# A recurrence with a routed expert layer: 16-bit row parts written once per token, and tiles loaded by transposing DMAs

**Profile.** The page is one execution under the profiler, slowest core; times in us unless marked ns, Lnnn a source line. Parts: engine busy times, 40 slices in busy tenths (PEclk is TensorE's granted clock), DMA queues, the critical chain, the costliest instruction groups (busy, mean ns, idle before and its releaser), DMA issues.

```text
span 505.2 us, 14513 instructions
## 1 busy us (share of the span) xinstructions
PE 421.4 (83%) x5001; PEld 371.0 (73%) x5001; DVE 261.3 (52%) x1162; ACT 214.4 (42%) x595; POOL 154.3 (31%) x246
## 2 busy tenths in 40 slices
PE   4665594478669999999999999999989799999960
PEld 3453483358449989999997999989879788888850
DVE  5677767776444664444578645654755133111231
ACT  2333452244335545555654455554444333343410
POOL 4001010012741007201650476500027773000752
PEclk9999995559558999999999999999999979999995
DMA  5689510000130012211231124221012343221241
GB/s 185 199 227 292 165 42 1 0 1 8 47 94 24 23 38 66 86 44 40 68 102 38 47 67 122 75 61 38 23 28 87 100 112 108 64 58 39 74 111 31
DMA packets 57950, 38.33 MB, mean 76 GB/s; under 512 B 3444, under 2 KB 54424, under 8 KB 57883
## 3 DMA queue, kind: packets, MB, share of 16 engines
q1 hardware_dynamic: 53498, 28.48, 19.7%
q0 software_dynamic: 4096, 8.40, 5.6%
q10 hardware_dynamic: 288, 0.52, 0.3%
HBM read 18.12 MB, written 19.27 MB: 74 GB/s over the span
## 4 chain that ended last, share of the span: by engine, by line
PE 61%; DVE 13%; POOL 8%; issue 8%; ACT 7%; DMA 2%; POOLq 0%; SPq 0%; ACTq 0%; DVEq 0%
PE eo_ps L926 20%; PE gate_ps L831 7%; POOL x_sorted L456 7%; PE z_ps L910 6%; PE z_ps L907 6%; PE z_ps L912 5%; PE z_ps L911 5%; PE gate_ps L791 4%; PE turn_ps L880 2%; ACT gates L502 2%; DVE uv L756 2%; PE eo_ps L924 2%; ACT tanh_c L511 2%; DVE gates L759 2%; DVE h_a L764 1%
## 5 line engine op out<-in xcount | busy, mean ns | idle before, releaser
L926 PE MATMUL eo_ps<-w,h 128*128 (+1 forms) x1048 | 150.7, 288 | 0.0
L926 PEld LDWEIGHTS eo_ps<-w,h 128*128 128x128 f32 x1048 | 129.5, 194 | 2.2 <-issue 0.2
L497 ACT ACTIVATE h<-z_ps,z_unit 128x512 f32<-128x512 f32 x131 | 89.4, 683 | 66.9 <-PE z_ps L912 66.1
L912 PE MATMUL z_ps<-x_hi,w 128*128 128x128 f16 x524 | 103.3, 225 | 0.0
L910 PE MATMUL z_ps<-x_hi,w 128*128 128x128 f16 x524 | 103.1, 226 | 0.0
L911 PE MATMUL z_ps<-x_lo,w 128*128 128x128 f16 x524 | 102.2, 224 | 0.0
L502 ACT ACTIVATE gates<-gate_ps,unit 128x128 f32<-128x128 f32 x128 | 47.0, 367 | 92.1 <-PE gate_ps L831 87.7
L831 PEld LDWEIGHTS gate_ps<-h_a,wh_parts 128*128 128x128 f16 x1016 | 41.9, 100 | 57.8 <-DVE h_a L764 55.5
L831 PE MATMUL gate_ps<-h_a,wh_parts 128*128 128x32 f16 x1016 | 47.0, 181 | 44.3 <-DVE h_a L764 44.3
L468 POOL DMA_INDIRECT got<-eo_sorted,place x64 | 61.0, 953 | 73.3 <-DMA eo_sorted<-eo_sb 51.3
L444 POOL TENSOR_TENSOR sum_eps<-sum_sq,eps_rms 128x1 f32<-128x1 f32 x32 | 6.8, 212 | 245.5 <-ACT square L508 245.5
(11 more groups left out here) (148 smaller groups left out, 549.2 us busy)
## 6 DMA issues: line engine op xcount, KB each, us to landing
x_in<-x_sorted SPq DMA_DIRECT2D x21, 256.0 KB, 4.0
eo_sorted<-eo_sb SPq DMA_DIRECT2D x21, 256.0 KB, 2.5
x_sorted<-zeros SPq DMA_DIRECT2D x3, 1472.0 KB, 12.1
x_all<-in_x_dram SPq DMA_DIRECT2D x32, 64.0 KB
w_raw<-in_L_ffn_ew_dram SPq DMA_DIRECT2D x2, 1024.0 KB, 7.5
w<-in_L_ffn_ew_dram SPq DMA_DIRECT2D x4, 512.0 KB, 7.1
out_dram<-x_all SPq DMA_DIRECT2D x32, 64.0 KB
x_sorted<-zeros SPq DMA_DIRECT2D x1, 1216.0 KB, 11.3
```

Source lines behind the costliest of these rows:

```text
L497: nc.scalar.activation(h[u % H_SLOTS][:, :], z_ps[u % 2][:, :], ACT.Relu, scale=z_unit[:, 0:1]).then_inc(s_relu, 1)
L912: last = nc.tensor.matmul(out_k, w1[:, 1, k, e, :], x_hi[q.i % 2][:, cols], start=False, stop=(k == KT - 1), skip_group_check=True)
L926: last = nc.tensor.matmul(eo, h[u % H_SLOTS][:, k * 128:(k + 1) * 128], w2[:, k, e, :], start=False, stop=(k == KT - 1), skip_group_check= ...
```

**Timings so far.**

- median of 3 runs: 506.9 us
- the profiled execution: its time, its span: 506.93 us, 505.2 us
- TensorE matmul busy: 421.4 us, 83%
- VectorE, ScalarE, GpSimd busy: 261.3, 214.4, 154.3 us
- chain that ended last: TensorE, VectorE, GpSimd, issue, ScalarE, DMA: 61, 13, 8, 8, 7, 2%
- mean granted TensorE clock: 0.914
- units of layer 1 evicted (`relu`): 131, 683 ns each

**Task.**

```python
# x (32, 128, 128); an LSTM over 128 steps gives hs; then a feed-forward layer with 8 experts, top 2, and a shared expert
a = xw_t + prev_h @ Wh                       # per step, 32 rows; gates i, f, o, g
next_c = sigmoid(f) * prev_c + sigmoid(i) * tanh(g)
next_h = sigmoid(o) * tanh(next_c)
normed = hs * rsqrt(mean(hs ** 2) + 1e-08) * norm_weight          # 4096 tokens of 128
shared = relu(normed @ sw1 + sb1) @ sw2 + sb2                     # 128 -> 512 -> 128
probs = sigmoid(normed @ router_w.T); scores, idx = top_k(probs, 2)
w = scores / (sum(scores) + 1e-06)
routed = sum over the 2 chosen experts of w * (relu(normed @ ew1[e] + eb1[e]) @ ew2[e] + eb2[e])
out = x + shared + routed
```

**Patch.** The normed row of a token is now scaled and split into a high and a low fp16 part once, as its group leaves PSUM (`x_row` holds both parts, 512 bytes a row as before), by ScalarE and VectorE, and rows are scattered in that form. Shared rows are stored to a DRAM tensor `x_rows`. Every quad, routed or shared, is loaded by one transposing DMA from DRAM into `x_parts`, which layer 1 reads directly; `turn`, `quad_hi` and `quad_lo` are gone. There are three `x_parts` buffers, and a load waits until layer 1 has read the quad three before. The bank that held the turned tiles becomes a third bank for layer 1 (`z_ps`). The plan has no turn steps: a quad's load begins 2 steps ahead of its first unit at the earliest, and a shared quad is ready four steps later than its turn was. The scale `X_SCALE` is moved into the constants that follow (not shown), and two setup transposes use other banks (not shown).

```diff
-XR_SLOTS, EO_SLOTS, G_SLOTS, H_SLOTS = 3, 2, 4, 3
+XT_SLOTS, EO_SLOTS, G_SLOTS, H_SLOTS, Z_SLOTS = 3, 2, 4, 3, 3
...
-        quads = [Quad(GS * QU * (q + 1) + 2, None, QU * q, QU) for q in range(G // QU)]
+        quads = [Quad(max(GS * QU * (q + 1) + 4, W1_AT + 4), None, QU * q, QU) for q in range(G // QU)]
...
-            ready = self.count[c] + CHUNKS[c] + 3
+            ready = self.count[c] + CHUNKS[c] + 1
...
-            q.turn = max(q.ready, free - 2, last + 2)
-            last = q.turn
-            self.turn_at[q.turn] = q
-            first = max(q.turn + 2, free)
+            first = max(q.ready, free)
             q.unit0 = n
             for j in range(q.units):
                 self.unit_at[first + j] = (q, j)
                 self.second_at[first + j + 1] = (q, j)
             n += q.units
-            free = first + q.units
+            q.first_at, free = first, first + q.units
             q.out = free + 1
             self.out_at[q.out] = q
+            begin = q.begin
+            if i >= XT_SLOTS:
+                begin = max(begin, quads[i - XT_SLOTS].first_at + quads[i - XT_SLOTS].units)
+            self.load.setdefault(begin, []).append(q)
...
+            self.keep[GS * (q.first + q.units) + 2] = q
...
-        x_row = sb("x_row", [128, G, D])
+        x_row = sb("x_row", [128, G, 2, D], F16)
...
-        x_in = [sb(f"x_in{i}", [128, QU, D]) for i in range(XR_SLOTS)]
-        x_hi = [sb(f"x_hi{i}", [128, QU * 128], F16) for i in range(2)]
-        x_lo = [sb(f"x_lo{i}", [128, QU * 128], F16) for i in range(2)]
+        x_parts = [sb(f"x_parts{i}", [128, 2, QU * 128], F16) for i in range(XT_SLOTS)]
...
-        z_ps = [ps(f"z_ps{i}") for i in range(2)]
+        z_ps = [ps(f"z_ps{i}") for i in range(Z_SLOTS)]
         eo_ps = [ps(f"eo_ps{i}") for i in range(2)]
-        turn_ps = ps("turn_ps")
...
-        x_sorted = [nc.dram_tensor(f"x_sorted{i}", (tiles(i) * 128, D), F32, kind="Internal").ap() for i in range(NC)]
+        x_sorted = [nc.dram_tensor(f"x_sorted{i}", (tiles(i) * 128, 2 * D), F16, kind="Internal").ap() for i in range(NC)]
+        x_rows = nc.dram_tensor("x_rows", (G * 128, 2 * D), F16, kind="Internal").ap()
...
+                if s in PLAN.keep:
+                    q = PLAN.keep[s]
+                    sp.wait_ge(s_misc_read, MISC.of("rows", q.first + q.units - 1) + 1)
+                    sp.dma_start(x_rows[q.first * 128:(q.first + q.units) * 128, :].rearrange("(u p) d -> p u d", p=128),
+                                 x_row[:, q.first:q.first + q.units, :, :].rearrange("p u k d -> p u (k d)")).then_inc(s_saved[q.s], 16)
                 for q in PLAN.load.get(s, []):
-                    sp.wait_ge(s_scatter[q.chunk], 32 * CHUNKS[q.chunk])
-                    if q.r >= XR_SLOTS:
-                        sp.wait_ge(s_turned, PLAN.routed[q.r - XR_SLOTS].i + 1)
+                    if q.shared:
+                        sp.wait_ge(s_saved[q.s], 16)
+                    else:
+                        sp.wait_ge(s_scatter[q.chunk], 32 * CHUNKS[q.chunk])
+                    if q.i >= XT_SLOTS:
+                        p = PLAN.quads[q.i - XT_SLOTS]
+                        sp.wait_ge(s_z, p.unit0 + p.units)
                     rows = slice(q.first * 128, (q.first + q.units) * 128)
-                    sp.dma_start(x_in[q.r % XR_SLOTS][:, 0:q.units, :],
-                                 x_sorted[q.chunk][rows, :].rearrange("(u p) d -> p u d", p=128)).then_inc(s_x_in[q.r % XR_SLOTS], 16)
+                    source = x_rows if q.shared else x_sorted[q.chunk]
+                    sp.dma_start_transpose(x_parts[q.i % XT_SLOTS][:, :, 0:q.units * 128], source[rows, :]).then_inc(s_parts[q.i % XT_SLOTS], 16)
...
-                                                    x_row[:, g, :], None).then_inc(s_scatter[c], 16)
+                                                    x_row[:, g, :, :].rearrange("p k d -> p (k d)"), None).then_inc(s_scatter[c], 16)
...
-            def quad_hi(q):
-                act.wait_ge(s_turned, q.i + 1)
-                nc.scalar.activation(x_hi[q.i % 2][:, 0:q.units * 128], turn_ps[:, 0:q.units * 128], ACT.Copy, scale=X_SCALE).then_inc(s_hi, 1)
...
-                nc.scalar.activation(h[u % H_SLOTS][:, :], z_ps[u % 2][:, :], ACT.Relu, scale=z_unit[:, 0:1]).then_inc(s_relu, 1)
+                nc.scalar.activation(h[u % H_SLOTS][:, :], z_ps[u % Z_SLOTS][:, :], ACT.Relu, scale=z_unit[:, 0:1]).then_inc(s_relu, 1)
...
-                if s - 1 in PLAN.turn_at:
-                    quad_hi(PLAN.turn_at[s - 1])
+                g = turns_rows(s - 1)
+                if g is not None:
+                    act.wait_ge(s_rms, g + 1)
+                    act.wait_ge(s_raw, g + 1)
+                    nc.scalar.mul(x_row[:, g, 0, :], misc_ps[:, 0:D], rms[:, g:g + 1]).then_inc(s_hi, 1)
                 if s in PLAN.unit_at:
                     relu(*PLAN.unit_at[s])
                 g = turns_rows(s - 1)
                 if g is not None:
-                    act.wait_ge(s_rms, g + 1)
-                    act.wait_ge(s_raw, g + 1)
-                    nc.scalar.mul(x_row[:, g, :], misc_ps[:, 0:D], rms[:, g:g + 1]).then_inc(s_misc_read, 1)
...
-            def quad_lo(q):
-                dve.wait_ge(s_hi, q.i + 1)
-                width = q.units * 128
-                nc.vector.scalar_tensor_tensor(x_lo[q.i % 2][:, 0:width], turn_ps[:, 0:width], X_SCALE, x_hi[q.i % 2][:, 0:width],
-                                               ALU.mult, ALU.subtract).then_inc(s_lo, 1)
...
-                if s - 1 in PLAN.turn_at:
-                    quad_lo(PLAN.turn_at[s - 1])
+                g = turns_rows(s - 1)
+                if g is not None:
+                    dve.wait_ge(s_hi, g + 1)
+                    nc.vector.scalar_tensor_tensor(x_row[:, g, 1, :], misc_ps[:, 0:D], rms[:, g:g + 1], x_row[:, g, 0, :],
+                                                   ALU.mult, ALU.subtract).then_inc(s_misc_read, 1)
...
-            def turn(q):
-                source = x_row[:, q.first:q.first + q.units, :] if q.shared else x_in[q.r % XR_SLOTS]
-                wait(pe, s_lo, q.i)
-                if q.i == 0:
-                    pe.wait_ge(s_w1_unit, 1)
-                if q.shared:
-                    pe.wait_ge(s_misc_read, MISC.of("rows", q.first + q.units - 1) + 1)
-                else:
-                    slot = q.r % XR_SLOTS
-                    pe.wait_ge(s_x_in[slot], 16 * PLAN.loads_before(slot, q.r + 1))
-                for j in range(q.units):
-                    last = nc.tensor.transpose(turn_ps[:, j * 128:(j + 1) * 128], source[:, j, :], ident[:, :])
-                last.then_inc(s_turned, 1)
-                if not q.shared:
-                    pe.wait_ge(s_experts, q.chunk + 1)
-                    packed[q.i] = nc.tensor.value_load(experts[0:1, q.word:q.word + 1], min_val=0, max_val=8 ** QU - 1)
...
-                    pe.wait_ge(s_lo, q.i + 1)
+                    slot = q.i % XT_SLOTS
+                    pe.wait_ge(s_parts[slot], 16 * PLAN.loads_before(slot, q.i + 1))
+                    if not q.shared:
+                        pe.wait_ge(s_experts, q.chunk + 1)
+                        packed[q.i] = nc.tensor.value_load(experts[0:1, q.word:q.word + 1], min_val=0, max_val=8 ** QU - 1)
                 if u == 0:
+                    pe.wait_ge(s_w1_unit, W1_UNITS)
                     pe.wait_ge(s_w1_lo, 1)
                     pe.wait_ge(s_bias, BIAS_SHARED)
                 if not q.shared and q.r == 0 and j == 0:
                     pe.wait_ge(s_w1_lo, X)
                     pe.wait_ge(s_bias, BIAS_ALL)
-                wait(pe, s_relu, u - 1)
+                wait(pe, s_relu, u - Z_SLOTS + 1)
                 e = expert_of(q, j)
                 live[u] = e
-                z, cols = z_ps[u % 2], slice(j * 128, (j + 1) * 128)
+                parts = x_parts[q.i % XT_SLOTS]
+                z, cols = z_ps[u % Z_SLOTS], slice(j * 128, (j + 1) * 128)
                 nc.tensor.matmul(z[:, :], bias[:, e, :], picks[:, :, :].rearrange("p k c -> p (k c)"), start=True, stop=False, skip_group_check=True)
                 for k in range(KT):
                     out_k = z[:, k * 128:(k + 1) * 128]
-                    nc.tensor.matmul(out_k, w1[:, 0, k, e, :], x_hi[q.i % 2][:, cols], start=False, stop=False, skip_group_check=True)
-                    nc.tensor.matmul(out_k, w1[:, 0, k, e, :], x_lo[q.i % 2][:, cols], start=False, stop=False, skip_group_check=True)
-                    last = nc.tensor.matmul(out_k, w1[:, 1, k, e, :], x_hi[q.i % 2][:, cols], start=False, stop=(k == KT - 1), skip_group_check=True)
+                    nc.tensor.matmul(out_k, w1[:, 0, k, e, :], parts[:, 0, cols], start=False, stop=False, skip_group_check=True)
+                    nc.tensor.matmul(out_k, w1[:, 0, k, e, :], parts[:, 1, cols], start=False, stop=False, skip_group_check=True)
```

(55 more changed lines are left out.)

**Predicted.** The prediction took TensorE to bound the kernel from about 147 us. Its sum was 506.9 - 6 (tail) - 12 (main stretch) + 4 (added latency), about 493 us, range 483 to 521.

**Outcome.** Change in run time: +1.1%.

With the change the kernel takes 512.18 us (median of 4 runs, 511.14 to 512.59) against 506.5 us before (median of 4 runs); the ratio is 1.0109, with a 95% interval of 1.0079 to 1.0139. The change makes it 1.1% slower.

The account below looks back on a forecast made before the run.

Parts of the forecast that it names:

- TensorE as the limit: From the first routed quad, about 147 us, TensorE bounds the kernel: busy 40.00 of 40 us between 200 and 240.
- the cost of the start: First routed quad and first two shared quads: added load and store latency that no backlog covers, charged at 4 us.
- the transfers, some 7 us: First two shared quads: the round trip through DRAM, store and load, takes some 7 us, against two steps.
- start a quad where it turned it before: In the plan: a quad starts at the step where it was turned before; no separate size given.
- 12 us in the main stretch: Between 147 us and the tail: some 23 quads hold up to 18 us, of which two thirds are credited.
- 6 us in the tail: In the tail: nine quads, at 0.7 us a quad, should give back 6 us once the transposes are gone.
- The 0.85 us for four transposes: In TensorE's queue: four transposes, one quad's, take 0.85 us; the change removes 131 transposes in 34 quads.
- The 0.7 us: At a tail quad boundary: layer 2 starts 2.76 us apart across a turn against 2.05 us, put down to the transposes.
- The strongest way to the other side: A 256 KB transposing load holds the queue over 10 us, in tail and start; near 520 us; 0.35 for slower overall.
- the wait for the last scatters: Ahead of the tail: scatters keep their 512-byte rows, so the wait for the last of them should stay unchanged.

**Why the prediction was wrong.**

It said 493 us, 13.5 us faster; the kernel takes 512.2 us, 5.7 us slower. TensorE as the limit was right: with three of four transposes left out of the kernel before, it took 4.7 us less. Two terms of the sum were mis-sized, and together they make up the miss. Below, the lag is how much later than in the kernel before a step of the recurrence begins.

**The main cause, the cost of the start.** The prediction charged 4 us for the new latency of the first quads, whose rows now go to DRAM and back. No run shows that term; what the runs show is a lag of 15.7 us by step 52. The prediction priced the transfers, some 7 us, which was near (7.8 us from the issue of the first store to layer 1), and not the queue they are issued from. SyncE was still issuing the loads of later groups of the input x until 67.5 us, so the store of the first shared rows started 11 us later than it could; TensorE stood 9.0 us for it, and by step 32 the recurrence lagged 9.4 us. With those sixteen loads issued behind the first quad's, and nothing else changed, the kernel took 504.4 us and not 512.2, which is faster than the 506.5 us of before. The Trainium skill, in "DMA: Bandwidth & Descriptors", Rules for kernel authors, advises to issue a transfer early and to wait on its semaphore late. The trace agrees: TensorE waited 9.0 us with the store issued at 67.6 us, and that wait is gone with it issued at 56.7 us.

A second wait, for the first routed quad, put 6 us more on the lag at step 50. The prediction had the plan start a quad where it turned it before; the plan starts this one at step 50, where its turn was at step 54. It is no clean loss: with a shared quad ahead of it, as before, the time stayed at 512.2 us.

**What the transposes gave back.** The prediction credited 18 us: 12 us in the main stretch and 6 us in the tail (the last 34 units, behind the recurrence). Measured were 7.6 us from step 52 to step 127 and 2.1 us in the tail. Of the 7.6 us a part is the wait at step 50 paid back: with the order of the quads as before, only 3.3 us were won from step 56 to step 127. Three steps of the estimate failed.

- The 0.85 us for four transposes was read at 147.5 us, where the granted clock was 0.50 of full speed (1.2 GHz, over 145 to 150 us). In the tail, at full clock (2.4 GHz), the next matmul followed 0.50 us after a turn began (451.96 to 452.46 us).
- The 0.7 us by which it took longer from one quad to the next in the tail were put down to the transposes. They were mostly the load of a register of TensorE with the quad's expert numbers (`value_load`), under which the transposes ran for nothing: with one transpose for four that step stayed at 2.85 us, with none at all it was 2.62 us, and with the register loads taken together at the head of a chunk it was 2.0 to 2.15 us.
- The change put that register load directly ahead of layer 1, where nothing covers it. With it issued two steps ahead, the kernel took 505.7 us: 6.5 us of what the transposes had freed had gone to it, all of it ahead of step 127.

With the loads of x later, the register load two steps ahead and the order as before, 9.6 us were won from step 56 to step 127, and the kernel took 497.2 us. That is near the 12 us credited, but not for the reason given: the transposes alone are worth 6 us in all, an estimate from the 4.7 us for three of four. What the rest is due to (the evictions of a quad gone, the third bank of layer 1) no run separates.

**What was feared and did not happen.** The strongest way to the other side, a transposing load of over 10 us, was wrong: those of four tiles landed in 3.5 us (median; 5.4 us at most) against 4.0 us for the plain ones, and two edits that leave the transposing loads as they are bring the kernel to 497.2 us together with the order of before. The Trainium skill, in "Advanced Engine Details and Errata", X-Bar Transpose (TRN2), calls transposing transfers as fast as plain ones. The trace agrees for the 256 KB of four tiles; the few known loads of three tiles took 3.8 us against 2.4 us.

The prediction also had the wait for the last scatters stay as it is. The start of the tail did stay: its first layer 1 began 36.4 us after the last step's activation, against 36.6 us before. But that was luck. The rows of its first quad were in SBUF 35.5 us after that activation, where they had been there at 32.3 us; 1.9 of these 3.2 us lie ahead of the issue of the load. It did not show, because before the change a turn, one more unit of backlog and an eviction followed on the rows, and now only a register load does (0.9 us). The 10.3 us for which TensorE waits there are no loss to be won back: with that wait at 4.9 us the time was the same, as the tail's start hangs on the last step and the scatters.

**What to carry to other kernels.**

When work moves from a compute engine to a DMA, price the place in the issuing engine's queue at that moment, not only the transfer: here sixteen loads that nobody needed yet cost 7.8 us. Read the cost of an operation at the clock of the stretch where it is to be saved, and before a gap is put down to what is seen in it, ask what else the program does there: a register load shows as "issue" only, and it had hidden the transposes. Where engines work in order, follow the lag of one recurring step through both traces; it shows in a few numbers where time is lost and won.

**What the runs showed of the hardware.**

- A transposing DMA of 256 KB of 16-bit rows landed no later than a plain one of fp32 (medians of 3.5 and 4.0 us), but held SyncE's queue for 1.23 us and not 0.36, and packets under 512 bytes rose from 3,444 to 37,780; the hardware queue's share of the DMA engines rose from 19.7% to 26.6%. No run showed a cost of that traffic.
- A register load on TensorE's queue stopped it for some 0.6 us in the tail, an estimate from 2.62 us between quads against 2.05 us inside one, with nothing in the list of waits but "issue". For the six of a chunk in a row, inside the recurrence, it was 2.8 us, and for nine in a row ahead of the tail 4.2 us.
- A load of a 64 KB group of x held SyncE's queue for 0.9 us.
